# A two-layer mixture-of-experts kernel: last down product of a tile over 128 rows, two weight subtractions later on VectorE, seven routed sums inside the tile loop

### What is the reference?

```python
# N = 1024 tokens, H = 256, E = 16 experts, K = 4 choices, I_MOE = 176, I_SH = 704
logits = h @ router_w.T
probs = softmax(logits)
top_vals, top_idx = top_k(probs, K)
top_vals = top_vals / top_vals.sum(-1)
comb = zeros((N, E)).at[arange(N)[:, None], top_idx].add(top_vals)
g = einsum('nh,ehi->eni', h, w_gate)
u = einsum('nh,ehi->eni', h, w_up)
y = einsum('eni,eih->enh', silu(g) * u, w_down)
routed = einsum('enh,ne->nh', y, comb)
shared = silu(h @ sh_gate) * (h @ sh_up) @ sh_down
out = x + routed + sigmoid(h @ sh_gate_w) * shared
```

### Which lines change?

The last of a tile's five down matmuls multiplies the low part of the hidden rows with the rest of the weights over all 128 rows where it took 48. On VectorE the first `w1_dn_low` goes to just ahead of the tile loop, the second into step 0, and the third from step 1 to step 3; in the freed places nothing is put. Of the 32 routed sums (`add_choice`), the first seven are made one a step in steps 40 to 46 of the loop, and those behind the loop are placed anew around the four late products.

```diff
--- before.py
+++ after.py
@@ -59,6 +59,7 @@
 SPLIT_AT = 6
 AT_ONCE = 8
 SORT_AT = 8
+ADDS_AT = 40
 PLANES_AT = SORT_AT + 8
 Y0_ROWS = N * K0 + Q_TILES * P
 assert SLOT_TILES * P - Y0_ROWS <= N * K0
@@ -1501,7 +1502,6 @@
             down_low(3)
             shared_prod(2, 1)
             shared_low(2, 1)
-            w1_dn_low(0)
             gate_up_low(4)
 
             def gu1_last_low(q):
@@ -1515,14 +1515,13 @@
 
             gu1_last_low(0)
             shared_prod(3, 0)
+            gu1_last_low(1)
             shared_low(3, 0)
-            gu1_last_low(1)
-            w1_dn_low(1)
             turned_low(0)
             shared_prod(3, 1)
             turned_low(1)
             shared_low(3, 1)
-
+            w1_dn_low(0)
 
             gated = [[hid_parts[:, (2 * m + s) * HALF:(2 * m + s + 1) * HALF] for m in range(KH)] for s in range(2)]
 
@@ -1553,6 +1552,14 @@
                 dve.wait_ge(t_hh, i + 1)
                 hi, lo = t_hidT[i % TURNED]
                 V.tensor_tensor(lo, hidT_ps(i), hi.bitcast(F32), ALU.subtract).then_inc(t_hTs, 1)
+
+            def add_choice(n):
+                k, t = n // NT, n % NT
+                dve.wait_ge(t_y[t], Y_BEFORE[t] + 16 * (k + 1))
+                if k:
+                    dve.wait_ge(s_fadd[t], k)
+                V.scalar_tensor_tensor(out=base(t), in0=y_row_in[n], scalar=r_ws[:, t, k:k + 1], in1=base(t),
+                                       op0=ALU.mult, op1=ALU.add).then_inc(s_fadd[t], 1)
 
             def round_rest(i):
                 q = i % REST_RING
@@ -1590,6 +1597,7 @@
             def step(i, j):
                 hidden(i)
                 if i == 0:
+                    w1_dn_low(1)
                     gate_shared(0)
                 if i < SLOT_TILES - LEAD:
                     turned_low(i + LEAD)
@@ -1603,9 +1611,13 @@
                     round_rest(i - REST_BACK)
                 if i == PLANES_AT:
                     sort_slots(6)
+                if i == ADDS_AT:
+                    dve.wait_ge(s_bc, 2 * KH)
+                if i >= ADDS_AT:
+                    add_choice(i - ADDS_AT)
                 if i == 2:
                     weights_low(5, tail_cols, s_whi, s_wg)
-                if i == 1:
+                if i == 3:
                     w1_dn_low(2)
                 if SORT_AT <= i < SORT_AT + 6:
                     sort_slots(i - SORT_AT)
@@ -1624,14 +1636,6 @@
                 up = late_ps[u][1]
                 V.tensor_tensor(late_hid[u][rows(tail)], late_silu[u][rows(tail)], up[rows(tail)], ALU.mult).then_inc(s_prod, 1)
 
-            def add_choice(n):
-                k, t = n // NT, n % NT
-                dve.wait_ge(t_y[t], Y_BEFORE[t] + 16 * (k + 1))
-                if k:
-                    dve.wait_ge(s_fadd[t], k)
-                V.scalar_tensor_tensor(out=base(t), in0=y_row_in[n], scalar=r_ws[:, t, k:k + 1], in1=base(t),
-                                       op0=ALU.mult, op1=ALU.add).then_inc(s_fadd[t], 1)
-
             def add_choices(n0, n1):
                 for n in range(n0, n1):
                     add_choice(n)
@@ -1643,16 +1647,14 @@
                 V.scalar_tensor_tensor(out=base(t), in0=Y[q // 2][s][:, (q % 2) * H:(q % 2 + 1) * H], scalar=sg[:, t:t + 1],
                                        in1=base(t), op0=ALU.mult, op1=ALU.add).then_inc(s_fadd[t], 1)
 
-            dve.wait_ge(s_bc, 2 * KH)
-            add_choices(0, 4)
+            early = SLOT_TILES - ADDS_AT
             late_product(2)
-            add_choices(4, 5)
             late_product(3)
-            add_choices(5, 8)
+            add_choices(early, early + 4)
             late_product(0)
-            add_choices(8, 13)
+            add_choices(early + 4, early + 9)
             late_product(1)
-            add_choices(13, K1 * NT - 2)
+            add_choices(early + 9, K1 * NT - 2)
             for t in range(NT // 2):
                 add_shared(t)
             add_choices(K1 * NT - 2, K1 * NT)
@@ -2073,7 +2075,7 @@
                 T.matmul(out_ps[i % 2], lo[:, 0:P], w_hi, start=False, stop=False)
                 pe.wait_ge(rest_rounded, ES + i + 1)
                 T.matmul(out_ps[i % 2], hi[:, P:2 * P], of, start=False, stop=False)
-                last = T.matmul(out_ps[i % 2], lo[0:I_REST, P:2 * P], of[0:I_REST], start=False, stop=True)
+                last = T.matmul(out_ps[i % 2], lo[:, P:2 * P], of, start=False, stop=True)
                 last.then_inc(t_dn, 1)
 
             def experts(i):
```

### What did one profiled run look like?

One profiled execution on the slowest core, in us unless ns is written; L12 is line 12 of the kernel. 1 busy time (PEld: TensorE's weight loads), 2 busy tenths in 40 slices (PEclk: granted clock), 3 DMA queues, 4 the chain that ended last, 5 costly groups with the idle time before them and its releaser, 6 DMA issues.

```text
span 404.1 us, 6629 instructions
## 1 busy us (share of the span) xinstructions
PE 373.2 (92%) x2008; PEld 313.6 (78%) x2008; DVE 235.9 (58%) x612; ACT 181.9 (45%) x393; POOL 177.2 (44%) x162
## 2 busy tenths in 40 slices
PE   3898899999999999999999898679999999999993
PEld 3877889787888888888787686458888888888772
DVE  6895564389512323342486975684666555555597
ACT  2644474254444454342336346335555555555410
POOL 0614764553253754423320248442344334276760
PEclk9999999999999999999978999898999999999998
DMA  6975363276733056631110384223555556477743
GB/s 216 381 283 178 89 209 131 72 270 244 291 134 130 33 202 234 210 117 39 40 41 1 113 275 117 69 65 105 172 158 169 170 162 159 148 203 218 220 121 104
DMA packets 38290, 63.56 MB, mean 157 GB/s; under 512 B 5168, under 2 KB 27056, under 8 KB 38096
## 3 DMA queue, kind: packets, MB, share of 16 engines
q1 hardware_dynamic: 33024, 48.85, 35.9%
q0 software_dynamic: 5232, 14.29, 12.9%
HBM read 47.66 MB, written 17.56 MB: 161 GB/s over the span
## 4 chain that ended last, share of the span: by engine, by line
PE 68%; DVE 14%; DMA 6%; issue 5%; ACT 3%; POOL 2%; SPq 1%; DVEq 0%; ACTq 0%; POOLq 0%
PE gu L1669 9%; PE gu L1671 8%; PE gu L1670 8%; PE gu L2043 6%; PE gu L2047 4%; PE gu L2044 4%; PE y L2076 3%; PE y L1669 2%; PE y L1670 2%; PE y L1671 2%; PE gu L1695 2%; DMA w_dn<-in_w_dn 2%; PE gu L2055 1%; PE gu L1982 1%; PE y L2075 1%
## 5 line engine op out<-in xcount | busy, mean ns | idle before, releaser
L669 POOL TENSOR_TENSOR w_lo<-w_raw,w_hi 128x768 fp32r<-128x768 f32 (+3 forms) x26 | 34.6, 1350 | 77.6 <-ACT w_hi L803 60.4
L1669 PE MATMUL gu<-act_hi,w_hi 128*128 128x512 f32 x128 | 53.1, 415 | 2.8 <-DVE hid L1147 1.9
L1670 PE MATMUL gu<-act_lo,w_hi 128*128 128x512 f32 x128 | 51.3, 401 | 0.0
L1147 DVE TENSOR_TENSOR hid<-silu,gu 128x512 f32<-128x512 f32 x24 | 16.5, 687 | 57.6 <-PE gu L1671 52.9
L1671 PE MATMUL gu<-act_hi,w_lo 128*128 128x512 f32 x120 | 48.2, 402 | 0.0
L1549 DVE TENSOR_TENSOR hid<-silu,gu 128x176 f32<-128x176 f32 x47 | 15.8, 336 | 42.4 <-ACT silu L1063 39.3
L832 ACT ACTIVATE hid_hi<-hid 128x512 fp32r<-128x512 f32 x24 | 15.2, 632 | 49.8 <-DVE hid L1147 49.8
L2043 PE MATMUL gu<-w_hi,xgT 128*128 x94 | 35.7, 381 | 0.7 <-ACT xgT L999 0.7
L1669 PEld LDWEIGHTS gu<-act_hi,w_hi 128*128 128x128 f32 x128 | 24.7, 193 | 9.2 <-DVE hid L1147 2.7
L2044 PE MATMUL gu<-w_lo,xgT 128*128 x94 | 30.6, 327 | 0.0
L1063 ACT ACTIVATE silu<-gu 128x176 f32<-128x176 f32 x47 | 14.9, 317 | 33.6 <-PE gu L2047 33.6
(11 more groups left out here) (410 smaller groups left out, 1023.6 us busy)
## 6 DMA issues: line engine op xcount, KB each, us to landing
y_k<-w_raw SPq DMA_DIRECT2D x47, 128.0 KB
w_raw<-in_w_gu SPq DMA_DIRECT2D x16, 352.0 KB, 5.1
w_raw<-in_wc SPq DMA_DIRECT2D x8, 576.0 KB, 6.3
w_split_f<-w_rest SPq DMA_DIRECT2D x31, 128.0 KB
w_hi_f<-in_w0s SPq DMA_DIRECT2D x6, 368.0 KB, 4.6
y_k<-hid SPq DMA_DIRECT2D x1, 2048.0 KB, 13.0
sg_b<-in_w_dr SPq DMA_DIRECT2D x4, 512.0 KB, 5.4
w_rest<-xgT SPq DMA_DIRECT2D x4, 512.0 KB, 3.4
```

The source lines that it names most:

```text
L669: nc.gpsimd.tensor_tensor(w_lo[par][:, w], w_raw[par][:, w], w_hi[par][:, w].bitcast(F32), ALU.subtract).then_inc(split, 1)
L1147: V.tensor_tensor(out[rows(tail)], silu[s][rows(tail)], up[rows(tail)], ALU.mult).then_inc(s_prod, 1)
L1669: T.matmul(out, w[0], x[0], start=start, stop=False)
L1670: T.matmul(out, w[0], x[1], start=False, stop=False)
```

### How fast was the old version?

| what | value |
|---|---|
| median of 3 runs | 407.11 us (406.87 to 408.47) |
| profiled execution: its own time | 406.31 us |
| profiled execution: span in the profile | 404.1 us |
| TensorE matmul busy | 373.2 us (92%) |
| VectorE busy | 235.9 us (58%) |
| ScalarE busy | 181.9 us (45%) |
| GpSimd busy | 177.2 us (44%) |
| DMA, mean over the span | 157 GB/s |
| VectorE subtraction of 128 x 512, result rounded (L1165) | 691 ns each |
| TensorE share of the chain that ended last | 68% |

### Faster or slower?

The kernel now needs 4.3% less time.

The changed kernel took 389.44 us (median of 4, 387.88 to 392.0) against 407.14 us: the ratio is 0.9565, 95% interval 0.9507 to 0.9623. It is faster by 4.35%. Every ratio here is of fast executions; only the profile of the variant with the three subtractions alone is of a slow one, 1.6% above the fastest of its kernel. The profiled execution took 388.75 us, its span is 386.6 us.

What follows compares the result with a forecast made beforehand. The prediction took TensorE to bound the tile loop. Its gains were 16.8 + 1.6 + 1.0 = 19.4 us, giving 387.7 us; with about 1 us held back it forecast 388.7 us, range 385 to 397.

Steps and rivals of the forecast that it cites:

- The row count: Tile loop: 128 rows throughout take 0.39 us from each of about 43 tiles, 16.8 us; step 2.38 to 2.0 us.
- The place ahead of the loop: Ahead of the tile loop: two subtractions of some 1.7 and 2.1 us leave VectorE's queue; 1 us gained.
- The stall of about 1 us ahead of the first down product: Step 4: the first down product may wait about 1 us, as all three subtractions must precede it.
- The end: Behind the loop: 1.6 us gained, 1.2 from three fewer sums behind the last product, 0.4 from the last row change.
- the last row change: Behind the loop: the last change of row count goes, 0.4 us gained.
- Held back for a denser loop: Tile loop: about 1 us held back for a denser loop meeting its sequencer, the rest-weight loads or DMA.
- The rival: Loads stay exposed by waits and register addresses; later subtractions delay steps 0 to 4 some 5 us; 411 us, slower 0.02.

### Why was the prediction right, and which of its terms were not?

The forecast was 388.7 us, 385 to 397; measured were 389.44 us, and 388.51 us in a second series. The cause is the one that was named, but the sum came out through errors that cancel.

**The row count is the main cause: right, a little too large.** The prediction read the down matmul over 48 rows at 0.31 us of the chain where its 128-row neighbour has 0.12, and the gate product behind it at 0.36 for 0.16, and took both as weight loads left uncovered by the change of row count. With the 128 rows alone the old kernel took 394.12 us, a ratio of 0.9714, and its step fell from 2.377 to 1.993 us; with 48 rows put back into the changed kernel the step was 2.377 again. The 0.384 us of a step is the 0.39 foreseen. A second 48-row matmul beside the first cost nothing (step 2.380), and 112 rows in place of 128 cost nothing (1.992), so the price is for going between 48 and 128 rows, 0.2 us each way. The term was 16.8 us; measured were 1.9 us in the first five steps, 13.8 in the next 36, and a loss of 1.2 in the last five tiles, 14.5 in all. The prediction counted 43 tiles as if the step were TensorE's to the end. In the last tiles it isn't: the rest weights of a tile land too late, and TensorE waits for them 0.9, 0.3 and 1.3 us. The last of these waits in the changed kernel, with VectorE's own wait for the load behind it:

```profile
360.02 0.34 DVE L1569 CAST w_hi<-w_split_f 128x256 fp32r<-128x256 f32 x1 [1.82 <-DMA w_split_f<-w_rest]
360.42 0.58 PE L2077 MATMUL y<-w_hi,silu_r 128*128 128x256 f32 x1 [1.30 <-DVE w_hi L1569]
```

Why they land late was not settled.

**The place ahead of the loop: right way, but forecast at less than a third of its size.** Forecast was 1 us from the two subtractions that leave it, put at 1.7 and 2.1 us; they took 1.49 and 1.75. From a mark ahead of all changes to the last down matmul of tile 5, the old kernel took 48.6 us, and 45.1 with the changed kernel's VectorE order at 48 rows; at 128 rows it was 46.5 and 41.6. So 3.5 to 5.0 us. Of that, 1.7 us is less waiting, somewhat over the 1 foreseen. The rest is TensorE's clock, which the prediction left out. By stretch (columns: length, then PE, PEld, DVE, ACT, POOL busy with the number of instructions, granted clock, DMA share, GB/s), the old kernel:

```profile
252.00:256.00 4.00, 1.42 (x6) 0.81 (x5) 3.60 (x3) 1.14 (x3) 3.16 (x3) 1.00 0.33 98
260.00:270.00 10.00, 8.55 (x45) 6.90 (x43) 6.97 (x17) 3.62 (x10) 3.08 (x3) 0.89 0.22 66
270.00:280.00 10.00, 8.46 (x45) 7.48 (x46) 6.33 (x20) 4.46 (x13) 3.09 (x3) 0.83 0.21 57
```

and the changed one:

```profile
260.00:270.00 10.00, 6.52 (x44) 5.17 (x43) 8.05 (x19) 5.16 (x15) 4.20 (x4) 1.00 0.22 66
270.00:280.00 10.00, 9.82 (x73) 9.74 (x74) 6.68 (x28) 5.43 (x18) 3.78 (x4) 1.00 0.54 161
```

The old kernel leaves TensorE idle for most of 252 to 256 us (1.42 of 4 busy), because one of the moved subtractions stands ahead of the turned rows that TensorE needs:

```profile
254.55 1.75 DVE L1497 TENSOR_TENSOR lora_store<-w_dn,lora_store 128x1536 fp32r<-128x1536 f32 x1
256.22 0.42 DVE L1514 TENSOR_TENSOR xgT<-gu,xgT 128x256 fp32r<-128x256 f32 x1
256.78 0.41 PE L1982 MATMUL gu<-cst,xg 128*128 128x128 f32 x2 [3.37 <-DVE xgT L1514]
```

Behind that it runs at the lower level, 1.2 GHz, for part of the time; what is missing from a full clock comes to 3.4 us. The changed kernel has less busy time in 260 to 270 us, but up to tile 5 no idle piece of its TensorE is longer than 1.17 us, and its clock stayed full. In four traces with the old order of subtractions 3.4 to 5.1 us of clock were missing before the last down matmul of tile 5, in ten with the new order 0 or 1.7; the changed kernel itself had 0 in one profile and 1.7 in another, with the same idle pieces, so part of it is chance. Take the missing clock away and the pairs of kernels agree on 1.6 to 2.0 us for the moved subtractions. That the clock is the link was read from this, not tried by itself. In time, the three subtractions moved alone gave 3.7 us (ratio 0.9909, 0.9864 to 0.9953). The stall of about 1 us ahead of the first down product was foreseen and measured at 1.17 us; with the third subtraction put back into step 1 the time was the same (388.32 against 388.51 us).

**The end: wrong sign.** Forecast was a gain of 1.6 us, of which 1.2 from three sums fewer behind the last late product. That piece was right: from the first late down product to the end, the old kernel took 13.9 us, and 12.8 with only the seven sums moved. The other 0.4, for the last row change, was about right too: from the last down matmul to the first late product 8.6 us for 8.9 with the 128 rows alone. But from the last down matmul to the end the changed kernel took 25.8 us where the old one took 22.8. Two things that the prediction did not look for cost it. Right behind TensorE's wait for the rest weights the clock fell to 0.55 for 3 us (that stretch took 9.9 us, 1.0 more than before; in three variants with like waits the clock stayed up and it took 8.6), and one gather on GpSimd took 4.85 us, 4.98 in the second profile, where others take 0.95 (3.1 us: from the first late down product to the end it is 15.9 where a kernel with the same order of sums, but no long gather in its profile, has 12.8). The waits of the changed kernel on its last stretch name it:

```profile
DVE xT L1561 <- DMA xgT_f<-y_k,slot_s: 2.8, 2, 1.6
```

The gathers are issued at 1.25 us each from about tile 31 on, so the denser loop does not bring their end as much forward as the rest: the last but three began 2.5 us ahead of the first late down product before the change and 0.4 us ahead of it after. More of them fall into VectorE's unbroken row of sums. Each long one ended 0.82 or 0.83 us after that row broke, which points to the row as what holds it; why others pass through it stays open.

**Held back for a denser loop: 1 us.** A loss was there, 1.2 us, but not in the steady step, which DMA's share of 0.80 left at 1.993 us: it is the wait for late rest weights in the last tiles that is told above.

Together: 14.5 for the rows, 1.7 for the waits ahead of the loop, 3.4 for the clock there, 1.1 for the sums, less 1.0 for the stretch in which the clock fell and 3.1 for the gather at the end, and 1.0 from before any change, 17.6 us; the spans differ by 17.5. The forecast of 19.4 less 1 held back met it by luck: 3 to 4 us of clock that it had not counted, and 1.0 from ahead of the change, made good what the end lost and the rows fell short of.

The rival, that waits and register addresses leave the loads uncovered and the later subtractions make the kernel slower, falls with the two runs on the rows.

### What carries over to other kernels?

Among matmuls over 128 rows, one over 48 costs two uncovered weight loads, 0.4 us here, and saves nothing: one more matmul of 256 columns at 48 rows instead of 128, beside the first, left the step as it was (2.380 for 2.377 us). So pad with zeros to 128 rows, or keep the short ones together (112 rows cost nothing here; what lies between 48 and 112 was not run). In a trace the sign is a weight load that starts with its matmul while its neighbours' start ahead. When the loop gets denser, look next at what is issued at its own pace (gathers on GpSimd, the loads of a short ring), and keep VectorE's long rows of sums with two SBUF inputs broken by ones that read PSUM while GpSimd issues gathers; here that took VectorE's wait for the gathered rows away in the profile, but no gain in time was shown.

### What did the runs show of the hardware that was not expected?

- The issue of a gather of results on GpSimd, 0.95 us as a rule, took 1.67 to 4.98 us in five of the traces, each time ending 0.82 or 0.83 us after VectorE's unbroken row of two-SBUF-input sums. With a PSUM input in those sums all four gathers in the row took 0.94 to 0.95 us. Other gathers passed through such rows untouched; what decides is open.
- The time lost to the granted clock between the mark ahead of all changes and tile 5 was 0, 1.7, 3.4 or 5.1 us in fourteen traces and nothing between. Over the whole program the clock also goes with the spread of one kernel: of the executions of the old kernel beside the first runs, one took 403.65 us at a mean granted clock of 0.987 and one 409.23 us at 0.971. The 0.016 of some 407 us is an estimated 6.5 us, where the times differ by 5.6.
- 112 rows are as good as 128 (step 1.992 and 1.993 us), 48 are not (2.377).
